# Squaring relu(k) on ScalarE, one group late, instead of on GpSimd

**Trace summary.** One profiled execution on the slowest core, in us unless ns is written; L12 is line 12 of the kernel. 1 busy time (PEld: TensorE's weight loads), 2 busy tenths in 40 slices (PEclk: granted clock), 3 DMA queues, 4 the chain that ended last, 5 costly groups with the idle time before them and its releaser, 6 DMA issues.

```text
span 1249.9 us, 24975 instructions; the slowest of 8 cores (1230.2 to 1249.9 us)
## 1 busy us (share of the span) xinstructions
PE 1049.9 (84%) x7696; PEld 598.4 (48%) x7696; DVE 978.3 (78%) x1729; ACT 643.6 (51%) x1044; POOL 152.3 (12%) x179
## 2 busy tenths in 40 slices
PE   0298879796979899439889889899999999899996
PEld 0144435453544455214445555555565555555553
DVE  1058888887888889878878878887888888778774
ACT  2375666574757555214444444555555554555552
POOL 1001111111101010020120110210300301201100
PEclk9999899898989899769999999999999999999998
DMA  9946677685464364383262453354563743734430
GB/s 160 188 114 142 135 189 161 144 186 118 136 123 148 68 178 144 115 181 112 98 171 78 161 161 120 127 178 161 155 212 117 218 155 122 241 112 153 150 114 34
DMA packets 80734, 180.56 MB, mean 144 GB/s; under 512 B 7776, under 2 KB 24160, under 8 KB 80608
## 3 DMA queue, kind: packets, MB, share of 16 engines
q1 hardware_dynamic: 57712, 105.49, 28.1%
q0 software_dynamic: 22896, 73.47, 24.1%
HBM read 134.84 MB, written 58.79 MB: 155 GB/s over the span
## 4 chain that ended last, share of the span: by engine, by line
PE 39%; DVE 28%; issue 16%; DMA 10%; ACT 4%; DVEq 1%; SPq 1%; ACTq 0%; POOL 0%; POOLq 0%
PE PS L597 20%; DVE a_cv L808 11%; PE PS L480 9%; DMA a_x<-x 5%; DMA b_XS<-xn_sp 4%; DVE b_xr L846 3%; PE PS L545 3%; ACT b_e L716 2%; DVE b_x L973 2%; PE PS L527 2%; PE PS L461 2%; DMA s_mask<-mask_t 2%; PE PS L522 1%; DVE a_fk L817 1%; DVE b_e L890 1%
## 5 line engine op out<-in xcount | busy, mean ns | idle before, releaser
L480 PE MATMUL PS<-a_xf,a_wq 128*128 128x512 bf16 x1536 | 350.7, 381 | 2.8 <-ACT a_xf L631 1.4
L808 DVE SCALAR_TENSOR_TENSOR a_cv<-a_vh,s_cw,a_cv 128x512 bf16<-128x512 bf16 x384 | 288.5, 751 | 41.4 <-DVE a_cv L808 0.9
L716 ACT ACTIVATE b_e<-PS,s_con 128x512 bf16<-128x512 f32 (+1 forms) x368 | 219.9, 632 | 164.0 <-PE PS L527 158.3
L480 PEld LDWEIGHTS PS<-a_xf,a_wq 128*128 128x128 bf16 x1536 | 146.9, 98 | 164.6 <-issue 8.5
L597 PE MATMUL PS<-s_wv,b_ka 128*128 128x512 bf16 x512 | 124.4, 387 | 19.0 <-DVE b_r L963 14.2
L597 PE MATMUL PS<-b_xk,s_wk 128*128 128x512 bf16 x512 | 122.9, 384 | 15.6 <-DVE b_x L973 13.0
L597 PE MATMUL PS<-b_wo,b_hf 128*128 128x512 bf16 x512 | 123.0, 384 | 9.9 <-DVE b_hf L994 9.9
L597 PE MATMUL PS<-s_wr,b_xr 128*128 128x512 bf16 x512 | 120.7, 379 | 4.4 <-DVE b_x L973 2.3
L545 PE MATMUL PS<-b_vc,b_e 128*128 128x129 bf16 x1288 | 95.0, 222 | 18.2 <-DVE b_e L897 18.2
L734 ACT ACTIVATE b_ka<-PS 128x512 bf16<-128x512 f32 x64 | 38.3, 598 | 107.4 <-PE PS L597 107.4
L527 PEld LDWEIGHTS PS<-b_q,b_kc 128*128 128x128 bf16 x784 | 63.6, 98 | 55.7 <-issue 1.6
(11 more groups left out here) (79 smaller groups left out, 1443.6 us busy)
## 6 DMA issues: line engine op xcount, KB each, us to landing
b_vc<-v_sp SPq DMA_DIRECT2D x72, 258.0 KB, 4.5
b_kc<-k_sp SPq DMA_DIRECT2D x72, 256.0 KB, 3.8
a_x<-x SPq DMA_DIRECT2D x32, 512.0 KB, 6.4
b_x<-x SPq DMA_DIRECT2D x32, 512.0 KB, 5.7
y<-b_x POOLq DMA_DIRECT2D x32, 512.0 KB, 2.9
v_sp<-a_vt POOLq DMA_DIRECT2D x8, 1032.0 KB, 6.8
xn_sp<-a_xf POOLq DMA_DIRECT2D x8, 1024.0 KB, 16.4
k_sp<-a_k POOLq DMA_DIRECT2D x8, 1024.0 KB, 8.4
```

Source lines behind the costliest of these rows:

```text
L480: last = e.matmul(bank(n % 3), a_wq[:, kc, 128 * m:128 * (m + 1)], a_xf[st % 2][:, kc, :], start=(kc == 0), stop=(kc == 7), skip_group_che ...
L716: e.activation(dst, src, AF.Exp, bias=s_con[:, 0:1], scale=SCL).then_inc(SM["ac_e"], 1)
L808: inst = e.scalar_tensor_tensor(out, vh[:, h, 2 + j:514 + j].rearrange("p (t c) -> p t c", t=4), s_cw[:, h, j:j + 1], out, ALU.mult, ALU.add)
```

**Starting point.**

| what | value |
|---|---|
| time, median of 3 | 1255.41 us |
| profiled execution, its own time | 1251.48 us |
| its span, slowest core (all: 1230.2 to 1249.9) | 1249.9 us |
| TensorE busy (matmul) | 1049.9 us, 84% |
| VectorE busy | 978.3 us, 78% |
| ScalarE busy | 643.6 us, 51% |
| GpSimd busy | 152.3 us, 12% |
| squares on GpSimd (64) | 73.1 us, 1144 ns each |
| mean granted TensorE clock, slowest core | 0.959 |

**Computes.**

```python
# per batch row: x is 4096 x 1024, H = 8 heads of 128
xn = layernorm(x)
# attention branch: each position attends to 14 earlier ones (offsets 0, 1, 2, 4, ... 4096),
# plus a causal convolution of v over 7 steps, plus linear attention; then @ Wo
a = xn + ripple(xn, Wqkv, Wo, conv_w)
# feed-forward branch
xr = mu_r * xn + (1 - mu_r) * shift(xn)
xk = mu_k * xn + (1 - mu_k) * shift(xn)
r = sigmoid(xr @ W_r.T)
k_act = square(relu(xk @ W_k.T))      # the squares that the change moves
f = r * (k_act @ W_v.T)
y = x + a + f
```

**Change tried.** The eight GpSimd products of each stretch are gone. ScalarE makes each square by an activation in place, right behind the relu of the next K product; the last square of a stretch comes in group 11, ahead of the tanh of the first R product. The V products wait on ScalarE's count of squares in place of GpSimd's. GpSimd is left with the stores of y in this pass.

```diff
@@ pool_prog, second pass
-            if d[0] == "K":
-                e.wait_ge(SM["ac_k"], 8 * d[1] + d[2] + 1)
-                e.tensor_tensor(b_ka[:, d[2], :], b_ka[:, d[2], :], b_ka[:, d[2], :], ALU.mult).then_inc(SM["po_ka"], 1)
@@ tensor_prog, dense, kind V
-                    e.wait_ge(SM["po_ka"], 8 * (a // 4 + 1))
+                    e.wait_ge(SM["ac_ka"], 8 * (a // 4 + 1))
@@ scalar_prog
+        def square(st, b):
+            e.wait_ge(SM["ac_k"], 8 * st + b + 1)
+            e.activation(b_ka[:, b, :], b_ka[:, b, :], AF.Square).then_inc(SM["ac_ka"], 1)
@@ scalar_prog, second pass, in each group
                 e.activation(b_ka[:, d[2], :], bank(n % 3), AF.Relu, scale=float(np.sqrt(0.5))).then_inc(SM["ac_k"], 1)
+                if d[2] > 0:
+                    square(d[1], d[2] - 1)
+            if d is not None and d[0] == "R" and d[1] % 4 == 0 and d[2] == 0:
+                square(d[1] // 4, 7)
             if d is not None and d[0] == "R":
```

More of the change, by code:

```diff
@@ L232, in build_nc @@
               "dv_m", "dv_t1", "dv_lo", "dv_h", "dv_ht", "dv_v", "dv_y1", "dv_w", "dv_fq", "dv_xk", "dv_xr",
-              "po_rstd", "po_halo", "po_ka"]
+              "po_rstd", "po_halo", "ac_ka"]
     SM = {n: stck.enter_context(nc.semaphore(n)) for n in names}
```

**Forecast.** TensorE was taken as nearly the bound in the K parts, made rougher by VectorE. Smoother K parts could give 11 us over 8 stretches; a third to a half was kept, 5 us off, giving 1250 us, range 1239 to 1260.

**Effect.** Run time went down by 0.64%.

The changed kernel takes 1246.67 us, the median of 20 runs, against 1255.16 us for the kernel before in as many. The ratio is 0.9936, with a 95% interval of 0.9914 to 0.9959: 0.64% less, or 8.0 us. The ratio is of executions in the chip's faster state alone and the medians are of all 20, so the medians lie 8.5 us apart.

What follows compares the result with a forecast made beforehand.

Steps and rivals of the forecast that it cites:

- a square on GpSimd costs VectorE about 0.6 us: K parts: each of GpSimd's 64 squares costs VectorE about 0.6 us, some 38 us; only what TensorE waits for counts.
- The gross gain: K parts of all 8 stretches: TensorE idling 4% instead of 9% would give 11 us.
- a gain of 1.4 us a stretch: One stretch's K part: TensorE idle 1.3 us instead of 2.7, a gain of 1.4 us.
- The squares on ScalarE: K parts: 64 added squares at 0.53 us each, 4.3 us on top of ScalarE's 15.1 in 31 us.
- these squares would eat a half to two thirds of the gross gain: K parts: of the 11 us, a third to a half is left after ScalarE's added squares: 5 us off.
- The way in which they cost: K groups: each square stands ahead of its group's exps, so exps and masks start 0.5 us later.
- The strongest way to the slower side: About half of 64 K groups: late exps hold scores' PSUM banks and masks, 0.2 us net each, 6 us more; slower: 0.16.

**Why the prediction was right, and what its sum had wrong.**

The main cause: GpSimd's products held up VectorE, and the change takes them away. (The second pass goes through 8 stretches of 512 rows; the K part of a stretch is the time in which relu(k) is made, from its first relu to its eighth.) With the squares on ScalarE, as changed, and products of the same size on GpSimd that nobody reads, the kernel took 1.0001 times the time of the kernel before; without those products it takes 0.9936 times that time. By the K parts, which are read more sharply than whole times, the products brought back 6.1 of 7.7 us; 1.0 us of the rest lies at two places where a square had come just before a VectorE instruction and held it up, and the product came just behind it and did not. The largest single piece lies at the start of the second pass, where four squares that had queued behind a store ran for 4.02 us beside VectorE's mixes of `b_xr`; the mixes fell from 9.36 to 5.38 us, and TensorE's wait behind them from 18.19 to 14.23 us.

The forecast was 1250 us, 5 us off; measured were 8.0 us (0.64%), and the direction and the mechanism held. Point by point:

- That a square on GpSimd costs VectorE about 0.6 us, some 38 us in all, was read from one mask of 1.60 us beside one of 0.96. VectorE's busy time fell by 32.3 us, 0.50 us for each square. Right in the main: some squares held up nothing.
- The gross gain, what the change would give if ScalarE's squares cost nothing, was put at 11 us, from TensorE's idle share in one K part (9%) against that in the groups behind (4%), as 1.4 us for each of eight stretches. With no squares on any engine the K parts and the groups behind the first were 11.9 us shorter than before. That the sum came out was luck, for "a gain of 1.4 us a stretch" is the step that failed. In the very stretch that it was read from, the K part is only 0.6 us shorter without any squares: of TensorE's 2.7 us of idle time there 1.8 us were waits for VectorE's sums of `b_x`, which stay at 1.8 us without the squares, and 0.94 us one wait for `b_hf`, which falls to 0.30. The seven later stretches give 0.95 us each in the mean. The first gives 5.2 us, mostly by the queue of squares at its start, which the forecast did not see. With only the first stretch's squares moved, the kernel took 0.9964 times the time before, a gain of 4.5 us; with only the others moved, their K parts were 3.0 us shorter.
- The squares on ScalarE were put at 0.53 us each, half of what twice the elements take, and they take 0.52 us from start to start. Right in size, but the working was off: one takes 624 ns, not half of 1061, and it is the overlap of neighbours, 0.10 us, that makes up for it. The Trainium skill (ScalarE: Activation LUTs, What ACT_TABLE_LOAD costs) gives 186 ns plus 0.833 ns per element for an activation with immediate scale and bias, and an overlap of about 93 ns between neighbours. That is 612 ns for 512 elements, an estimate by that page; the trace has 624 ns and an overlap of 0.10 us.
- That these squares would eat a half to two thirds of the gross gain was too much, by the K parts. They cost 3.6 us over seven stretches and 0.5 to 0.6 us in the first, 4.2 of 11.9 us, about a third. (Whole times give 5.9 of 14.0 us, with intervals of 4 to 5 us to each side, and can't decide it.) This term, mis-sized by 2 us, and the gross gain, by 1 us, make the 3 us between forecast and result.
- The way in which they cost was given in part. Exps and masks did come 0.5 us later, but of eight late exps in a stretch TensorE feels one, since on VectorE `b_hf` stands behind the mask: TensorE's wait for it before the output projection of group 7 is 0.82 us with the squares and 0.30 us without. In the last four stretches this takes back 0.5 of about 0.7 us, so there the change is worth 0.2 us a K part in the mean; in the second to fourth it is worth 0.6 to 1.0, for there TensorE also waited 0.49 to 0.69 us for `b_t` before, and no more after.
- The strongest way to the slower side, score banks held by late exps, did not happen: TensorE's waits for exps before its scores were 4.4 us in the whole second pass before, and 4.5 after. The 1262 us that the forecast gave for this way also lay outside its own range, which ended at 1260.

**What to carry to other kernels.**

Elementwise work on GpSimd beside a busy VectorE isn't free merely because GpSimd has room: look in the timeline for VectorE instructions of one form with two durations, and see whether the longer ones overlap GpSimd's. Look above all at places where GpSimd's work queues behind a wait and then comes in one burst, for here moving one burst of four off the critical path, 4.0 us, was worth more than moving the 56 products of the later stretches, 3.1 us, after the 3.6 us that ScalarE's squares took back. And before a work is put ahead of another on an engine that has room, follow who stands behind the delayed result in the next engine's order, not only who reads it: here it was `b_hf`, behind a mask that TensorE did not wait for.

**What the runs showed of the hardware that was not expected.**

That VectorE is slowed was visible before. That it can be held for just as long as GpSimd works was not expected: four products of 4.02 us together made eight mixes 3.98 us longer, and one of these mixes has a record of 4.72 us where 0.74 is usual. GpSimd is held in turn: its products of 1.04 us run up to 1.77 us where VectorE was first. In the kernel before, each core has 39 records of VectorE in the second pass that are longer than others of their form; each of them overlaps a square, and all are of instructions that read two tensors from SBUF (masks, mixes, the sum of `b_t`, `b_fq`). Of the instructions that read PSUM, 60 overlap a square and none is longer. One of them, which reads one of its inputs from PSUM, ran beside a square at its usual 0.68 us:

```profile
896.26 1.04 POOL L420 TENSOR_TENSOR b_ka<-b_ka 128x512 bf16<-128x512 bf16 x1 [1.69 <-ACT b_ka L734]
896.38 0.68 DVE L994 TENSOR_TENSOR b_hf<-PS,b_cv 128x1024 bf16<-128x1024 bf16 x1
```

The Trainium skill (SBUF — State Buffer, Who interferes with whom) says that a VectorE instruction with two SBUF inputs and a GpSimd instruction that reads SBUF contend for a shared port, and that the one that comes second is fully blocked until the first is done. These times agree with its rule of who holds whom and for how long; that it is a port, no run here shows.

ScalarE's square, whose tile lies in SBUF, took longer (624 ns) than the relu that reads PSUM (598 ns) with as many elements. Whether the source or the function makes the difference, no run here shows.
